# Weights laid out by the host, a new prologue, and generator entries from full squares

## The edit

- The host lays out weights and biases as the kernel uses them: biases as last rows, query and key columns in stack order, the last 17 rows of the two large weights repeated for their six parts, the transposed P, and the generator's weights as 145 full squares of 64 x 64 with zeros on and below the diagonal.
- The prologue has 10 chain steps instead of 14 and turn -1 eight instead of four. The modulation columns are projected directly from the weights. Only batch 0 goes through float32 projections; batch 1's queries and keys move into turn -1 and use bfloat16 rests, and its split is GpSimd's. Values of batch 0 move into the prologue.
- The bfloat16 parts of the weights are made by casts and masked differences in place, with no DMA.
- The transposes of the generator weights and their copies are gone. Two products of 2048 entries (turn 1, slots 0 and 3) give full squares, which leave by four DMAs and come back by two, the latter issued after the shift of the next batch.
- The exponential begins in turn 2; the squarings are spread over turns 2 to 7 as 1, 2, 3, 3, 2, 3.
- In the chain's steps a scalar_tensor_tensor and a tensor_tensor of one column become tensor_scalar.

```diff
-    PROLOGUE_STEPS = 14
+    PROLOGUE_STEPS = 10
...
-            at = PROLOGUE_STEPS + (t + 1) * NS + n - NS // 2
+            at = PROLOGUE_STEPS + (t + 1) * NS + n
...
-        BASIS_TURN = (R + 1 - PROLOGUE_STEPS - NS // 2) // NS
-        EXPM = 3
+        BASIS_TURN = (R + 1 - PROLOGUE_STEPS) // NS - 1
+        ENTRIES = {(1, 0): 0, (1, 3): 1}
+        EXPM = 2
         SQUARES = {}
-        for t in range(EXPM, B):
-            for n in ((7,) if t == EXPM else (3, 5, 7) if t < B - 1 else (3, 4, 5, 7)):
+        for t, slots in ((EXPM, (7,)), (3, (3, 7)), (4, (3, 5, 7)), (5, (3, 5, 7)), (6, (3, 7)), (7, (3, 5, 7))):
+            for n in slots:
                 SQUARES[t, n] = len(SQUARES)
         assert len(SQUARES) == SQUARINGS
 
-        TURNED = [(0, 7), (1, 6), (2, 5), (3, 5), (4, 5), (6, 5), (7, 5), (7, 6)]
...
-            def wrT(j, bank):
-
-                i, b = divmod(j, 2)
-                lo, hi = (128, C) if b else (0, 128)
-                if j == 0:
+            def entries(i, bank):
+
+                if i == 0:
                     pe.wait_ge(s("wr_loaded"), 32)
-                m = claim(pe, bank, "wrT", j)
-                for r in range(4):
-                    last = tr(m[0:hi - lo, VP * r:VP * r + VP], wr[:, 4 * i + r, lo:hi], ident[0:VP, 0:VP])
-                filled(last, "wrT", j)
-
-            def entries(bank):
-                await_drain(pe, "wrT", 6)
-                await_drain(pe, "wrT", 7)
-                m = claim(pe, bank, "v", 0)
-                quarters(m, (wrT_a, wrT_b), NV // 4, 0)
-                filled(quarters(m, (wrT_a, wrT_b), NV // 4, 1), "v", 0)
+                m = claim(pe, bank, "v", i)
+                quarters(m, wrT_a, wrT_b, 2048 * i, 512, 0)
+                filled(quarters(m, wrT_a, wrT_b, 2048 * i, 512, 1), "v", i)
...
+                            qk("qk2", (2,), 1, 6)
                         if n == 1:
+                            qk("qk01", (0, 1), 1, 5)
+                        if n == 2:
...
-            for k in range(PROLOGUE_STEPS):
-                chain(range(k, k + 1))
-                if k == 0:
-                    siluT()
-                if k == 1:
-                    conditioning()
-                if k == 2:
-                    modulation_columns()
-                    transpose_h(0, 6)
-                if k == 3:
-                    pe.wait_ge(s("wqk_ready"), 8)
-                    qk("qk2", (2,), 0, 7)
-                if k == 4:
-                    qk("qk01", (0,), 0, 5, 0)
-                if k == 6:
-                    qk("qk01", (1,), 0, 5, 1)
-                    transpose_h(1, 6)
-                if k == 7:
-                    modulation_rests()
-                if k == 8:
-                    qk("qk2", (2,), 1, 7)
-                if k == 10:
-                    qk("qk01", (0,), 1, 5, 0)
-                if k == 12:
-                    qk("qk01", (1,), 1, 5, 1)
+            chain(range(0, 1))
+            modulation_columns(0)
+            chain(range(1, 2))
+            conditioning(0)
+            conditioning(1)
+            chain(range(2, 3))
+            transpose_h(0, 6)
+            chain(range(3, 4))
+            qk("qk2", (2,), 0, 7)
+            chain(range(4, 5))
+            qk("qk01", (0,), 0, 5, 0)
+            chain(range(5, 6))
+            qk("qk01", (1,), 0, 5, 1)
+            chain(range(6, 7))
+            modulation_rests()
+            chain(range(7, 8))
+            values(0, 7)
+            chain(range(8, 9))
+            modulation_columns(1)
+            chain(range(9, 10))
+            transpose_h(1, 6)
...
+            def stack_of_weights():
+
+                cols = slice(0, 3 * C)
+                dve.wait_ge(s("wrest_loaded"), 32)
+                nc.vector.tensor_copy(whigh[:, cols], wrest[:, cols]).then_inc(s("wstack_ready"), 1)
+                dve.wait_ge(s("wstack_ready"), 1)
+                nc.vector.scalar_tensor_tensor(out=wrest[:, cols], in0=whigh[:, cols], scalar=masks[:, 0:1], in1=wrest[:, cols],
+                                               op0=ALU.mult, op1=ALU.add).then_inc(s("wstack_ready"), 1)
...
-                then(nc.vector.scalar_tensor_tensor(out=gp[:, 1:2], in0=gm[:, k:k + 1], scalar=gp[:, 0:1], in1=below[:, k:k + 1], op0=ALU.mult, op1=ALU.mult))
+                then(nc.vector.tensor_scalar(gp[:, 1:2], gm[:, k:k + 1], gp[:, 0:1], below[:, k:k + 1], ALU.mult, ALU.mult))
...
-                then(nc.vector.tensor_tensor(piv[:, 1:2], piv[:, 0:1], qst[:, k:k + 1], ALU.mult))
+                then(nc.vector.tensor_scalar(piv[:, 1:2], qst[:, k:k + 1], piv[:, 0:1], None, ALU.mult))
...
+                            act.dma_start(wrT_a[:, :], w_rot[0:128, :]).then_inc(s("wr_loaded"), 16)
+                            act.dma_start(wrT_b, w_rot[128:C + 1, :]).then_inc(s("wr_loaded"), 16)
...
-            def upper_rows(pairs):
-
-                for i in pairs:
-                    ends = [sum(R - 1 - j for j in range(r + 1)) + 1 for r in (i, i + 1)]
-                    step = ends[1] - ends[0]
-                    src = scr_v[:, ends[0] - R:ends[0]]
-                    if i + 1 < R - 1:
-                        sp.dma_start(up[i:i + 2, :, :], bass.AP(src.tensor, src.offset, [[step, 2], [NV + 1, B], [1, R]])).then_inc(s("up_loaded"), 16)
-                    else:
-                        sp.dma_start(up[i:i + 1, :, :], src.rearrange("(a b) n -> a b n", a=1)).then_inc(s("up_loaded"), 16)
+            def entries_out():
+
+                for i in range(2):
+                    await_drain(sp, "v", i)
+                for q in range(4):
+                    sp.dma_start(scr_v.rearrange("b (h q i) j -> q b h (i j)", h=2, q=4)[q], vsb[32 * q:32 * q + B, :, :]).then_inc(s("v_written"), 16)
+
+            def upper_rows():
+
+                sp.wait_ge(s("v_written"), 64)
+                for i in range(2):
+                    rows = slice(R // 2 * i, R // 2 * i + R // 2)
+                    sp.dma_start(up[rows, :, :], scr_v.rearrange("b i j -> i b j")[rows]).then_inc(s("up_loaded"), 16)
...
-                    sp.wait_ge(s("up_zeroed"), 1)
-                    await_drain(sp, "v", 0)
-                    sp.wait_ge(s("v_ready"), 1)
-                    sp.dma_start(scr_v, vsb).then_inc(s("v_written"), 16)
-                    sp.wait_ge(s("v_written"), 16)
-                    upper_rows(range(0, 16, 2))
-                if t == 2:
-                    upper_rows(range(16, R, 2))
+                    entries_out()
                 if real(t + 1):
                     shift(t + 1, 0)
+                if t == 1:
+                    upper_rows()
...
+    w_rot = np.zeros((C + 1, R, R), np.float32)
+    iu, ju = np.triu_indices(R, k=1)
+    w_rot[0:C, iu, ju] = f['L1_cond_W'].T
+    w_rot[C, iu, ju] = f['L1_cond_b']
```

More of the change, by code:

```diff
@@ L19, in cond_seq_program @@
     R = p_mat.shape[1]
-    NV = w_rot.shape[0]
+    NV = w_rot.shape[1]
     LT = L // 128
@@ L87, in cond_seq_program @@
         pbm = sb("pbm", [CB, R])
-        wr = sb("wr", [VP, VR, C])
         wrT_a = sb("wrT_a", [128, NV])
[L90 to L99, removed]
+        late = sb("late", [128, NV])
+        wrT_b = late[0:CB + 1, :]
+        csb = sb("csb", [128, 2 * B])
+        cexp = sb("cexp", [128, 2 * B])
+        cden = sb("cden", [128, 2 * B])
+        crec = sb("crec", [128, 2 * B])
+        siluT = sb("siluT", [128, 2, 32])
         ada = sb("ada", [B, 6 * C])
@@ L316, in conditioning, with quarters @@
[L316 to L326, removed]
-                for i in range(2):
-                    last = tr(st_bank[1][0:CB, B * (4 + i):B * (5 + i)], ada[:, C * i + 128:C * i + C], ident[0:B, 0:B])
+            def quarters(bank, a, b, cols, n, part):
+                for i in range(4):
+                    at = slice(cols + n * i, cols + n * i + n)
+                    if part == 0:
+                        last = mm(bank[32 * i:32 * i + 32, 0:n], siluT[:, 0, :], a[:, at], start=True, stop=False)
+                    else:
+                        last = mm(bank[32 * i:32 * i + 32, 0:n], siluT[0:CB + 1, 1, :], b[0:CB + 1, at], start=False, stop=True)
+                return last
@@ L402, in transpose_h @@
                 pe.wait_ge(s("normed"), n + 1)
-                if n < 2:
-                    if n:
-                        pe.wait_ge(s("hTf_ready"), n)
+                for lt in range(LT):
+                    last = tr(m[:, 128 * lt:128 * lt + 128], hb[:, n % 2, lt, 0:128], ident[:, :])
+                if n < 1:
+                    filled(last, "hT", n)
                     for lt in range(LT):
@@ L408, in transpose_h @@
                     last.then_inc(s("hTf_filled"), 1)
[L409 to L412, removed]
                     return
-                pe.wait_ge(s("h_parts"), n - 1)
+                if n == 1:
+                    pe.wait_ge(s("identb_ready"), 1)
+                pe.wait_ge(s("h_parts"), n)
                 for lt in range(LT):
@@ L582, in turn_a @@
```

(45 more changed lines are left out.)

428 lines of the change are left out of this document (184 added, 244 removed).

## The computation

```python
B, L, C, H, D, FF = 8, 256, 144, 16, 9, 576; R = 64
ada = silu(cond) @ W_ada + b_ada                    # 8 x 864: shifts, scales, gates
h = modulate(layernorm(x), shift_msa, scale_msa)
x = x + gate_msa * (attention(h, W_qkv, b_qkv) @ W_proj + b_proj)   # softmax over 256 keys, 16 heads
h = modulate(layernorm(x), shift_mlp, scale_mlp)
x = x + gate_mlp * (gelu(h @ W_fc1 + b_fc1) @ W_fc2 + b_fc2)
U, _ = qr(P)                                        # P is 144 x 64
v = silu(cond) @ W.T + b                            # 8 x 2016, the upper triangle of A
A[:, iu, ju], A[:, ju, iu] = v, -v                  # 64 x 64 per batch
z = x @ U
x = x + (z @ expm(A) - z) @ U.T
```

## Baseline

| What | Value |
| --- | --- |
| time, median of three runs (lowest to highest) | 358.68 us (358.49 to 359.44) |
| profiled execution: span from first to last instruction | 356.2 us |
| PE busy | 289.1 us (81%) |
| DVE busy | 234.2 us (66%) |
| ACT busy | 139.0 us (39%) |
| POOL busy | 120.7 us (34%) |
| mean granted TensorE clock | 0.908 of full speed |
| chain that ended last | PE 45%; DVE 28%; SPq 8%; issue 6%; ACT 5% |

### Profiler output for the unedited kernel

How to read it: one execution, slowest core, us unless ns; L and a number is a source line. 1 busy time by engine, 2 the same in 40 slices (tenths; PEclk the granted TensorE clock), 3 DMA queues, 4 the chain that set the end, 5 groups by cost and what they waited for, 6 DMA issues and landing times.

```text
span 356.2 us, 7385 instructions
## 1 busy us (share of the span) xinstructions
PE 289.1 (81%) x2613; PEld 174.7 (49%) x2613; DVE 234.2 (66%) x714; ACT 139.0 (39%) x254; POOL 120.7 (34%) x309
## 2 busy tenths in 40 slices
PE   2897877998888948899898989898777979788664
PEld 1333434555344525455555545564554645576453
DVE  6758657677669849769798898653625455544542
ACT  2212112589756616445556554654123222300100
POOL 6720822407035680244280524126283000000000
PEclk9999999699999969789999999999899999956555
DMA  3924230224623122113123000000000000000004
GB/s 122 284 59 134 64 87 21 74 74 82 186 48 83 58 64 65 44 35 82 40 61 94 2 1 5 3 4 1 0 0 2 1 2 0 0 2 1 0 2 133
DMA packets 20284, 17.99 MB, mean 50 GB/s; under 512 B 3541, under 2 KB 18087, under 8 KB 20122
## 3 DMA queue, kind: packets, MB, share of 16 engines
q1 hardware_dynamic: 19638, 16.38, 17.0%
q10 hardware_dynamic: 610, 1.14, 1.1%
HBM read 12.32 MB, written 4.81 MB: 48 GB/s over the span
## 4 chain that ended last, share of the span: by engine, by line
PE 45%; DVE 28%; SPq 8%; issue 6%; ACT 5%; DMA 2%; POOL 1%; DVEq 0%; ACTq 0%; POOLq 0%
DVE nm L957 9%; PE m L665 7%; SPq L260 4%; PE pst L270 4%; PE m L494 4%; PE m L292 4%; PE pst L387 3%; PE m L276 2%; PE pst L647 2%; PE ps L455 2%; SPq L1390 2%; PE pst L271 2%; PE pst L475 2%; PE ps L647 2%; DVE gp L764 2%
## 5 line engine op out<-in xcount | busy, mean ns | idle before, releaser
L957 DVE TENSOR_REDUCE nm<-ps 128x4 f32<-128x1024 f32 x64 | 78.0, 1219 | 30.9 <-PE ps L455 29.0
L1192 ACT ACTIVATE pex<-pst 128x1024 f32<-128x1024 f32 x64 | 65.6, 1025 | 39.8 <-PE pst L475 38.9
L794 DVE TENSOR_SCALAR pm<-m 64x1 f32<-64x1 f32 x64 | 13.6, 213 | 38.9 <-PE m L292 38.4
L494 PE MATMUL m<-pex,ve 128*32 128x256 f32 x512 | 36.0, 401 | 0.0
L292 PE MATMUL m<-qst,ident 64*64 64x64 f32 (+42 forms) x128 | 20.4, 238 | 16.5 <-DVE qst L800 15.8
L455 PE MATMUL ps<-ks,qs 54*128 54x256 bf16 x256 | 27.7, 297 | 6.7 <-DVE nm L957 6.6
L475 PE MATMUL pst<-qs,ks 56*128 56x256 bf16 x256 | 26.3, 284 | 8.1 <-DMA qs<-nmT 6.4
L1535 POOL TENSOR_TENSOR xin<-xin,res 128x288 f32<-128x288 f32 x16 | 12.7, 793 | 59.5 <-DVE res L986 59.5
L276 PE MATMUL m<-gm,ident 64*64 64x65 f32 x126 | 23.6, 274 | 11.3 <-DVE gm L765 8.1
L276 PEld LDWEIGHTS m<-gm,ident 64*64 64x64 f32 x126 | 13.8, 154 | 32.0 <-DVE gm L765 19.7
L292 PEld LDWEIGHTS m<-qst,ident 64*64 64x64 f32 x128 | 13.3, 145 | 31.1 <-DVE qst L800 23.9
(11 more groups left out here) (270 smaller groups left out, 573.5 us busy)
## 6 DMA issues: line engine op xcount, KB each, us to landing
scr_qk<-parts SPq DMA_DIRECT2D x24, 144.0 KB, 2.0
qs<-scr_qk SPq DMA_DIRECT2D x96, 36.0 KB
ks<-scr_qk SPq DMA_DIRECT2D x72, 36.0 KB
gates<-scr_ada SPq DMA_DIRECT2D x2, 576.0 KB, 6.5
out_dram<-xin SPq DMA_DIRECT2D x8, 144.0 KB, 2.0
wr<-in_L_cond_W_dram SPq DMA_DIRECT2D x1, 1134.0 KB
xin<-in_x_dram SPq DMA_DIRECT2D x1, 864.0 KB, 5.2
ks<-scr_qk ACTq DMA_DIRECT2D x24, 36.0 KB
```

The source lines that it names most:

```text
L494: last = mm(m[32 * j:32 * j + 32, 0:L], columns[:, 32 * (4 * g + j) - 16 * second:][:, 0:32], pex[:, n % 4, 2 * e + i, :], start=(n % 4 == ...
L957: nc.vector.tensor_reduce(nm[:, lt, :, 2 * g:2 * g + 2], ps2[:, :, :].rearrange("p e (h l) -> p e h l", h=2), AX.X, ALU.max, negate=True). ...
L1192: nc.scalar.activation(pex[:, n % 4, :, :], pst[0][:, :, :], ACT.Exp, scale=ATT_SCALE).then_inc(s("exp_done"), 1)
```

## Forecast, written ahead of the run

It took TensorE and both batches' parts to bound the first row maximum, and SyncE's queue to set the end of two later turns. Terms 6 + 3 + 3 + 5 + 2 + 1 = 20 us gave 338 us, range 327 to 349.

## Measured

The kernel now needs 2.8% more time.

| | before | after |
| --- | --- | --- |
| time, median (lowest to highest) | 359.06 us (358.49 to 360.34) | 369.67 us (367.82 to 372.14) |
| ratio to before, 95% interval | | 1.028 (1.022 to 1.034) |
| profiled execution: time, span | span 356.2 us | 372.14 us, span 370.3 us |
| mean granted TensorE clock | 0.908 | 0.870 |
| PE, DVE, ACT, POOL busy | 289.1, 234.2, 139.0, 120.7 us | 289.0, 227.2, 134.4, 120.7 us |

The change made the kernel 2.8% slower. On another chip the same kernel took 366.9 us beside 361.1 us of before, a ratio of 1.017 (1.011 to 1.022). Ratios, and from here on the times of experiments, rest on a kernel's fast executions alone, those within 1.5% of its fastest; expectations written before a run may quote the median of all executions, up to 4 us higher. No engine is busier than before, and VectorE and ScalarE are less busy, so the loss is waiting.

The account below looks back on a forecast made before the run.

Parts of the forecast that it names:

- 6 in the prologue and turn -1: Up to turn 0: about 10 us taken from the prologue, some 6 us left after work moves into turn -1.
- 3 in turn 0: Turn 0: ScalarE's 8 us of generator weight copies vanish; 3 us counted because TensorE is nearly as busy.
- 3 and 5 in turns 1 and 2: SyncE's queue: entries' store and row loads ahead of shifts go; 3 us of 4.9 and 5 us of 7.7 gained.
- 2 by spreading the exponential's squarings: Later turns: squares only change turns, which lightens the later ones, 2 us.
- 1 by the small operations: Chain's steps: the reflections' small operation in another form may give 1 us.
- the strongest way to the other side: Before turn 0: squares' load and batch 1's GpSimd split delay scores some 20 us, 361 us; chance of slower 0.05.

Follow-up runs that it names:

- the kernels with the early load: Kernels built on after with the full squares' load moved to SyncE's queue in the prologue; that move alone took 358.5 us, ratio 0.996.
- the kernel with early load and rows on two queues: The 358.5 us early-load kernel with batch 1's twelve K row transfers on ScalarE's queue, Q rows staying on SyncE's: 352.5 us, ratio 0.978.

## Afterwards

### Why the prediction was wrong

**What was forecast.** 20 us of gain, to 338 us: 6 in the prologue and turn -1 (the stretch up to the first scores of batch 0), 3 in turn 0, 3 and 5 in turns 1 and 2 by taking transfers off SyncE's queue, 2 by spreading the exponential's squarings, 1 by the small operations. Measured: 369.7 us beside 359.1, a ratio of 1.028 (1.022 to 1.034), with the profiled span 14.1 us longer.

**The main cause.** The generator's full squares, 2.3 MB, are loaded from ScalarE's queue at 47.6 us, and batch 1's second and third bfloat16 parts are stored from 49.3 us on. The store of the second took 17.1 us where such a store takes 2.0. The stacks, the shift and the first scores wait for it, so turn 0 began at 73.8 us instead of 59.4. With only this load moved to the prologue the kernel took 358.5 us, ratio 0.996 (0.992 to 1.001), and turn 0 began at 64.6 us; with half of the bytes there the store took 11.2 us. By the Trainium skill, page "DMA: Bandwidth & Descriptors", section "Queues, rings and completion order", each DMA engine takes turns between the queues it has work for, a packet at a time. The trace agrees: from 59.0 to 66.6 us packets of 16 KB and of 512 bytes alternate one to one.

**Most of the 17.1 us is one engine's.** The squares have 145 rows. The first 128 were spread over the engines; the other 17, 272 KB, went through one of the 16, at 0.61 us a row. Of the store's 16 landings 15 had come 6.8 us after its issue, the last one came 10.4 us later, when the 17 rows were through and the engines were otherwise almost idle. With half of the bytes these stretches were 5.5 and 5.7 us. No run tests the 17 rows apart from the rest of the load; that spreading them would have saved most of the loss is an estimate from these landings.

**The step that failed: 6 us of gain up to turn 0.** It became a loss of 14.4 us. The prediction weighed float32 matmuls against each other and took TensorE for the limit of that stretch, with nothing in the sum for the load and for batch 1's longer way through GpSimd and one queue. It did name the two as the strongest way to the other side, with 20 us of wait and 361 us for the time, but worked neither out from rows and gave them 0.05. The bytes alone would not have told it: 2.3 MB at the 425 GB/s that the trace of after reaches are 5.5 us. Batch 1's path could have been added up: 4.1 us of GpSimd's split, 2 us to store and 8.7 us to issue 24 row transfers on one queue, between the projection and the first shift. The time from the first maximum to turn 0 was 17.4 us before, 33.2 us after, and 22.6 us with the load out of the way: 10.6 us for the load, 5.2 for batch 1's own path. Of the latter 2.3 us came back when ScalarE's queue issued half of the rows again.

**The prologue's own gain was mostly lost too.** The first maximum moved from 42.0 to 40.6 us only. VectorE waited 5.1 us at the start for the attention weights and masks, and the key (K) rows of batch 0 waited on ScalarE's queue behind a copy that needs batch 1's normalised rows; with those rows issued first the maximum came at 36.4 us and the kernel took 365.5 us.

**Turn 0: right in sign, undersized.** Without ScalarE's 8 us of weight copies it took 20.2 us instead of 25.1, a gain of 4.9 us where 3 were forecast. No run separates the copies from what else changed: with the load in the prologue, so that turn 0 began 9 us earlier, it took 20.8 us.

**Turn 1: no gain.** 3 us of gain were forecast; in one profile of the kernel 2.7 us were lost, in another it took 21.6 us as before. The loss was a shift that took 6.4 us behind the gates' 1.1 MB, and it does not come in every execution. The gain was priced too high: a store and eight loads of 4.9 us left the queue ahead of the next batch's shift, but four stores, 2.9 us to issue, took their place. What spends the remaining 2 us was not found.

**Turn 2: the gain was real and spent at once.** With the exponential left in turn 3 it took 19.5 us, 4.6 us under the 24.1 us of before, where the queue had been priced at 7.7. With the exponential in it, it took 25.9 us in the same kernel and 24.5 in after: the exponential costs 6.4 us there, where the forecast had left 2.7 for it.

**Turns 3 to 7: nothing.** 2 us were forecast from spreading the squarings. Turn 3 stayed at 27 to 28 us although the exponential had left it, because GpSimd makes the MLP's weight parts (8.5 us) just ahead of a split and a shift. With that work moved to turn 0, where GpSimd waits, turn 3 took 22.4 us and the kernel 360.9 us, ratio 1.003.

**The small operations.** In the kernel after they are worth nothing measurable in the whole time, 366.9 us with the new forms and 367.1 without, though turns 4 and 5 are 0.3 to 0.4 us shorter each. In the kernel before they alone gave 355.0 us from 361.1, more than the 1 us forecast; the old form's waits for GpSimd are part of it, but why it is so much is open.

### What to carry to other kernels

Before a bulk load is moved, list what small transfers the critical path has in flight in the next ten microseconds, whatever queue they are on, and put the load behind them: doing this for squares, gates and MLP weights, with batch 1's rows on two queues and the weight parts in a wait of GpSimd's, gave 348.1 us, ratio 0.963 (0.958 to 0.967), from the kernel that had been 2.8% slower. Look at how the load's rows spread over the engines, too, and not only at its bytes: a view of the DMA queues with almost no traffic while a transfer is still out points to a single engine. Work taken off a queue pays in the turn where that queue was last, and only until the next thing in the same turn ends last, so moved work must be priced in the turn that receives it. Here a transfer split in two collided twice.

### What the runs showed of the hardware

- A store of 144 KB that lands in 2.0 us at the median took 11.2 us behind 1.16 MB and 17.1 us behind 2.3 MB issued on another engine's queue 1.7 us earlier. The load's 17 last rows shared one DMA engine: there it moved one 16 KB packet (0.61 us) for each 512-byte packet of the store, and the store landed only when its share on that engine had.
- Shifts of 4 KB took 5.98 to 6.86 us behind bulk loads and stack rows, 2.7 and 3.2 us behind the MLP weights in the kernels with the early load, 1.7 to 2.0 us without; behind the same gates the shift was once 6.4 us and once short enough to stay out of the chain.
- A `tensor_scalar` with one column and a per-partition scalar took 204 to 207 ns every time in 63 uses; the `tensor_tensor` of the same product took 151 ns at best and 539 at worst. For the other operation the `scalar_tensor_tensor` took 210 to 1935 ns, the `tensor_scalar` with two such scalars 264 to 268. By the Trainium skill, page "SBUF — State Buffer", section "Who interferes with whom", a VectorE instruction with two SBUF inputs contends with a GpSimd instruction that reads SBUF, and one with at most one SBUF input doesn't, outside the modes that use both ports. The trace agrees in that, of these operations, only the forms with two tensor inputs have long ones, and in that all five of more than 0.5 us of the `scalar_tensor_tensor` end within 0.02 us of a `tensor_tensor` of GpSimd's. A larger `tensor_scalar` (8x144, one tensor input) did take 3.43 us beside a memset of GpSimd's and 0.22 us in another run.
- From turn 7 to the end the same work took 135.7 us at a mean granted clock of 0.83 in after, 132.6 at 0.86 in the kernel with early load and rows on two queues, and 130.9 at 0.88 in the fastest kernel. Differences of a few microseconds between kernels can come from there.
- The same kernel stood at 1.028 beside one set of runs of before and at 1.017 beside another, more than either interval suggests.
